# State space stage of a four-stage kernel: side steps at other places between the scan units, in two PSUM banks in turn

## Time and profile before

| | |
|---|---|
| time, median of 3 executions | 1583.13 us (1581.77 to 1611.63) |
| profiled execution: its time | 1586.98 us |
| profiled execution: span of the slowest core (8 cores: 1575.3 to 1585.2) | 1585.2 us |
| mean granted TensorE clock, median of die 0 and die 1 | 0.917, 0.909 |
| busy over the span: PE, DVE, ACT, POOL | 1285.7, 1059.7, 643.7, 583.6 us |
| state space scans on DVE in the stretch 90 to 340 us (L712 and L706) | 54, 39 and 17, with mean 1280, 1221 and 1246 ns |
| mult on DVE in the same stretch (L690) | 92, mean 676 ns |

### The profile page before, as it was taken

How to read it: one execution, slowest core, us unless ns; L and a number is a source line. 1 busy time by engine, 2 the same in 40 slices (tenths; PEclk the granted TensorE clock), 3 DMA queues, 4 the chain that set the end, 5 groups by cost and what they waited for, 6 DMA issues and landing times.

```text
span 1585.2 us, 16737 instructions; the slowest of 8 cores (1575.3 to 1585.2 us)
## 1 busy us (share of the span) xinstructions
PE 1285.7 (81%) x5108; PEld 524.5 (33%) x5146; DVE 1059.7 (67%) x1445; ACT 643.7 (41%) x1031; POOL 583.6 (37%) x347
## 2 busy tenths in 40 slices
PE   4788798753689899999999999995379995599699
PEld 1233233231323333333333333334124433122257
DVE  1788889948788676767777778875387732685112
ACT  5565766521223322322323232423226674157522
POOL 1556566721195555555564644550120000000000
PEclk9889999975799999999999999999679998689879
DMA  3447666520101201010101020100451000400000
GB/s 105 110 121 139 136 150 143 160 62 7 32 24 33 56 16 35 11 40 1 45 6 39 9 74 1 39 20 1 111 129 65 2 2 27 96 1 1 1 0 7
DMA packets 47796, 81.60 MB, mean 51 GB/s; under 512 B 10208, under 2 KB 17000, under 8 KB 47176
## 3 DMA queue, kind: packets, MB, share of 16 engines
q1 hardware_dynamic: 47712, 80.54, 20.6%
HBM read 68.47 MB, written 8.13 MB: 48 GB/s over the span
## 4 chain that ended last, share of the span: by engine, by line
PE 51%; DVE 13%; ACT 7%; issue 7%; POOL 2%; SPq 2%; DMA 2%; another core or an unknown queue 1%; DVEq 0%; POOLq 0%; ACTq 0%
PE ps L1340 7%; PE ps L1295 7%; PE ps L1313 7%; PE ps L1274 5%; PE ps L2289 4%; PE ps L2261 4%; PE ps L2242 3%; ACT shared L1465 3%; DVE n_MX L2423 3%; PE ps L2602 2%; PE ps L1267 2%; PE ps L2611 2%; PE ps L1299 2%; DVE s_MX L1637 2%; DVE ps L690 1%
## 5 line engine op out<-in xcount | busy, mean ns | idle before, releaser
L1870 POOL TENSOR_TENSOR s_PA<-s_PA,shared 128x1024 f32<-128x1024 f32 x96 | 229.0, 2385 | 80.0 <-ACT shared L1465 72.5
L1465 ACT ACTIVATE shared<-ps 128x1024 f32<-128x1024 f32 x128 | 130.9, 1024 | 271.3 <-PE ps L1299 268.3
L2423 DVE TENSOR_REDUCE n_MX<-ps 128x1 f32<-128x512 f32 (+1 forms) x320 | 173.1, 601 | 66.7 <-remote 22.0
L748 POOL TENSOR_TENSOR m_PR<-m_HH,m_CS 128x512 f32<-128x512 f32 x128 | 161.3, 1269 | 73.6 <-issue 35.2
L2358 ACT ACTIVATE n_P<-ps 128x512 f32<-128x512 f32 (+2 forms) x320 | 148.2, 535 | 66.8 <-PE ps L2264 43.3
L519 PE MATMUL ps<-m_PR,ident 128*128 128x512 f32 x256 | 143.4, 649 | 15.7 <-POOL m_PR L748 11.8
L1637 DVE TENSOR_REDUCE s_MX<-ps 128x2 f32<-128x1024 f32 x128 | 147.2, 1194 | 3.3 <-PE ps L1283 3.2
L1295 PE MATMUL ps<-s_QK 64*128 64x512 f32 x512 | 140.9, 626 | 6.1 <-DVE XTB L1629 2.4
L1629 DVE TENSOR_TENSOR XTB<-ps,s_GVJ 128x1024 f32<-128x1024 f32 x64 | 78.2, 1223 | 89.4 <-PE ps L1274 88.0
L1340 PE MATMUL ps<-s_OG,s_WO 128*128 128x512 f32 x256 | 127.4, 620 | 0.7 <-DVE s_OUTT L1681 0.5
L1313 PE MATMUL ps<-shared,s_V 128*64 128x512 f32 x512 | 127.3, 619 | 0.0
(11 more groups left out here) (357 smaller groups left out, 2009.0 us busy)
## 6 DMA issues: line engine op xcount, KB each, us to landing
m_CS<-m_rows_c SPq DMA_DIRECT2D x128, 256.0 KB, 4.1
m_BS<-m_rows_c SPq DMA_DIRECT2D x20, 256.0 KB, 6.9
s_WV<-in_s_v SPq DMA_DIRECT2D x8, 512.0 KB, 3.6
s_WO<-in_s_o SPq DMA_DIRECT2D x8, 512.0 KB, 3.9
g_w<-in_g_w SPq DMA_DIRECT2D x2, 2048.0 KB
s_TA<-XTB SPq DMA_DIRECT2D x56, 64.0 KB, 2.3
shared<-n_parts SPq DMA_DIRECT2D x5, 384.0 KB
n_KS<-n_parts SPq DMA_DIRECT2D x5, 384.0 KB
```

The lines of the kernel that those rows point to most:

```text
L748: g.tensor_tensor(self.PR[n % 4][:, :], self.HH[n % self.NHH][:, :], self.CS[n % self.NCS][:, :], ALU.mult).then_inc(self.prod_done, 1)
L1465: s.activation(self.P[g % 4], ps, ACT.Exp).then_inc(*r.take(step))
L1870: g.tensor_tensor(PA, PA, P, ALU.add).then_inc(self.add_done, 1)
L2423: v.tensor_reduce(self.MX[:, q, hh, hp, t:t + 1], r.ap((*step, hh))[:, 0:width], AX.X, ALU.max).then_inc(*r.take((*step, hh)))
```

```diff
--- before.py
+++ after.py
@@ -249,33 +249,47 @@
             self.__setattr__(name, ctx.enter_context(nc.semaphore("m_" + name)))
 
 
-    SIDE = 5
+    SIDE = {("rows", 0): 5, ("post", 0): 4, ("dt", 1): 5, ("soft", 1): 5, ("in", 0): 4, ("in", 1): 5, ("bc", 0): 4,
+            ("dt", 0): 5, ("soft", 0): 5, ("in", 2): 4, ("in", 3): 5}
+
+    def side(self, step):
+        return self.SIDE[step[0], step[2] if len(step) > 2 and step[0] != "post" else 0]
 
     def sides(self, n):
 
-        at = {}
+        at = {i: [] for i in range(2 * self.NS)}
         if n > 0:
-            at[1] = [("gate", n - 1, 1)]
-            at[3], at[4] = [("post", n - 1)], [("post_t", n - 1)]
-        at[5], at[6] = [("dt", n, 1)], [("dt_t", n, 1), ("ln", n, 1)]
-        at[8], at[9] = [("soft", n, 1)], [("soft_t", n, 1)]
-        at[17] = [("gate", n, 0)]
+            at[2] += [("gate", n - 1, 1)]
+            at[4] += [("post", n - 1)]
+            at[6] += [("post_t", n - 1)]
+        at[5] += [("dt", n, 1)]
+        at[6] += [("dt_t", n, 1)]
+        at[7] += [("ln", n, 1)]
+        at[9] += [("soft", n, 1)]
+        at[11] += [("soft_t", n, 1)]
+        at[18] += [("gate", n, 0)]
         if n + 1 < len(self.items):
             x = n + 1
             if self.items[x][1] == 0:
-                at[0] = [("norm", x)]
-                at.setdefault(1, []).append(("rows", x))
-                at[2] = [("rows_t", x)]
-            at[11], at[12] = [("in", x, 0)], [("in_t", x, 0)]
-            at[14], at[15] = [("in", x, 1)], [("in_t", x, 1), ("silu", x, 0)]
-            at[17] += [("bc", x)]
-            at[18], at[19] = [("bc_t", x)], [("c_out", x), ("dt", x, 0)]
-            at[20] = [("bc_mid", x), ("bc_res", x)]
-            at[21] = [("bc_lo", x), ("dt_t", x, 0), ("ln", x, 0)]
-            at[23], at[24] = [("soft", x, 0)], [("soft_t", x, 0)]
-            at[25], at[26] = [("in", x, 2)], [("in_t", x, 2)]
-            at[27], at[28] = [("in", x, 3)], [("in_t", x, 3)]
-            at[30] = [("silu", x, 1)]
+                at[0] += [("norm", x)]
+                at[1] += [("rows", x)]
+                at[3] += [("rows_t", x)]
+            at[11] += [("in", x, 0)]
+            at[13] += [("in_t", x, 0)]
+            at[14] += [("in", x, 1)]
+            at[16] += [("in_t", x, 1), ("silu", x, 0)]
+            at[18] += [("bc", x)]
+            at[19] += [("bc_t", x)]
+            at[20] += [("c_out", x)]
+            at[21] += [("bc_sub", x), ("dt", x, 0)]
+            at[22] += [("bc_mid", x)]
+            at[23] += [("bc_res", x), ("dt_t", x, 0)]
+            at[24] += [("bc_lo", x), ("ln", x, 0)]
+            at[25] += [("soft", x, 0)]
+            at[26] += [("in", x, 2)]
+            at[27] += [("soft_t", x, 0), ("in_t", x, 2)]
+            at[28] += [("in", x, 3)]
+            at[30] += [("in_t", x, 3), ("silu", x, 1)]
         return at
 
     def first(self):
@@ -284,7 +298,7 @@
                 (("in", 0, 0), 0), (("in_t", 0, 0), None),
                 (("in", 0, 1), 1), (("in_t", 0, 1), None), (("silu", 0, 0), None),
                 (("in", 0, 2), 2), (("in_t", 0, 2), None), (("in", 0, 3), 0), (("bc", 0), 1), (("in_t", 0, 3), None),
-                (("silu", 0, 1), None), (("bc_t", 0), None), (("c_out", 0), None), (("dt", 0, 0), 2), (("dt_t", 0, 0), None),
+                (("silu", 0, 1), None), (("bc_t", 0), None), (("bc_sub", 0), None), (("c_out", 0), None), (("dt", 0, 0), 2), (("dt_t", 0, 0), None),
                 (("bc_mid", 0), None), (("bc_res", 0), None), (("ln", 0, 0), None), (("bc_lo", 0), None),
                 (("soft", 0, 0), 0), (("soft_t", 0, 0), None)]
 
@@ -346,12 +360,12 @@
                 out.extend([("scan", m), ("prod", m)])
                 if m >= self.LAG:
                     out.append(("sum", m - self.LAG))
-                for step in sides.get(i, []):
-                    put(step, self.SIDE)
+                for step in sides[i]:
+                    put(step, self.side(step) if step[0] in self.IN_PSUM else None)
         for m in range(total - self.LAG, total):
             out.append(("sum", m))
         for step in (("gate", N - 1, 1), ("post", N - 1), ("post_t", N - 1)):
-            put(step, self.SIDE)
+            put(step, self.side(step) if step[0] in self.IN_PSUM else None)
         return out, place
 
     def by_pool(self, m):
@@ -671,7 +685,7 @@
                 ins.then_inc(self.norm_done, 1)
             elif kind == "others":
                 self.stats(v, own, 1, 2, 2 - 1)
-            elif kind == "bc_t":
+            elif kind == "bc_sub":
                 fill = "bc", n
                 v.wait_ge(self.bc_hi, n + 1)
                 if n > 0:
```

## The result

The changed kernel takes 1565.06 us (median of four executions), the kernel before 1583.13 us in its first three executions and 1586.26 us with one more beside the changed one. The ratio is 0.9857, with a 95% interval of 0.982 to 0.9894: 1.4% faster, 22.6 us of 1583.13 (interval 17 to 28). Some executions are slow whatever the kernel (one of the changed kernel's, 1660.14 us, in which the cores of one die show a clock of 0.84), and ratios are taken from the fast ones alone.

The account below looks back on a forecast made before the run. VectorE was taken to set the pace where the change acts. Savings of 9, 5.5 and 6.5 us make 21, less 2 for TensorE: 1583 less 19 is 1564 us, range 1554 to 1580.

Parts of the forecast that it names:

- VectorE sets the pace, so its waits show in full: State space stage: VectorE, busy 43.8 to 48.1 of 50 us, has little slack, so nearly all saved waits shorten the stage.
- The gates, 9 of 10.2 us: VectorE's waits ahead of the gates, 10.2 us: each gate waits one unit longer, which was to save 9 us.
- U, 5.5 of 7.1 us: VectorE's waits ahead of U, 7.1 us: two units later saves 5.5; the first U, before the loop, stays.
- The residue, 6.5 of 6.8 us: VectorE's waits ahead of the projected rows' residue, 6.8 us: standing two units later was to save 6.5 us.
- 2 us off for TensorE: At the convolutions, TensorE's backlog comes nearer to the scans, same work in less time: 2 us off the saving.
- The 5.9 us for GpSimd's product stay: VectorE's waits for GpSimd's product in the other kind of unit, 5.9 us, were to remain unchanged.
- The three waits: VectorE's waits ahead of gates, U and residue, of which the change was to save 21 us together.
- The way to the other side: At seven changes of half, late U and dt delay first decays, 3.6 us each: 25 us lost against 21, about 1587 us.

## Why the prediction was right

The prediction was 1564 us with a range of 1554 to 1580, and 1565.06 us was measured.

**The main cause.** VectorE's reading steps stand further behind the steps that fill their tiles. Its waits ahead of three steps, the gates, the making of U and the residue of the projected rows, were 21.5 us of the 275 us of the stage (medians of eight cores) and are 1.8 us now; all its idle time fell from 29.5 to 6.8 us, and the time by 22.6 us (by the ratio, 17 to 28). The kernel before with these three steps alone moved, and what has to keep its order with them, ran in its one bank at 0.9887 of its time with 2.7 us of these waits. The second bank alone, at the old places, ran at 1.0012.

**VectorE sets the pace, so its waits show in full.** Right. The stage became 24.9 us shorter for 22.7 us of idle time less. About 1.2 us of the rest are the second subtraction of the residue, whose three runs in the loop take 3.9 us in all where they took 5.0. The later stages hardly changed, as forecast: the median core's span is 26.2 us shorter, 24.9 of it in this stage.

**The gates, 9 of 10.2 us.** Nearly right. 7.6 us went in the median core (9.4 to 1.8), and with the gates alone put back behind their old units 9.4 us came back and the ratio went from 0.986 to 0.993. TensorE still catches up with its sums right ahead of a gate (1.88 us for four matmuls in a row, 2.22 before), yet VectorE waits 0.17 us there where it waited 2.15: it only has something else to do meanwhile.

**U, 5.5 of 7.1 us.** The size was that of the slowest core: the median core waited 4.1 us, and all of it went (two cores keep 0.9 and 1.1). The reason for keeping 1.6 back was wrong, as the first U, at 44 us, lies ahead of the stretch in which the 7.1 us were counted. Of the two units that the prediction gives U one is new: it stands two units behind its fill, where it stood one. That was enough for waits of up to 1.9 us.

**The residue, 6.5 of 6.8 us.** Right: all 7.2 us of the median core went, and 0.8 us ahead of the second subtraction with them. With the first subtraction alone put back behind the copies 6.7 us returned.

**2 us off for TensorE.** This step was too large. TensorE, with the same work in less time, was to come nearer to the scans. VectorE's waits for the rows of B that TensorE spreads ("dbx") and for decays grew by 0.4 us in the median core (2.13 to 2.56), all of it behind the convolutions of the first quarter of the stage in that trace. With all side steps in one bank at the new places these waits were 5.8 us, and 2.1 us more stood ahead of gates and U. So the second bank, to which the prediction gave no term, earns nothing by itself (1.0012), and by the traces saves about 5 us of waits once tiles are held longer; the times, 0.9874 with one bank and 0.9857 with two, don't settle it.

**The 5.9 us for GpSimd's product stay.** Not shown, and mis-stated as a fixed size. This wait, in the units whose product GpSimd makes from rows that a DMA brings, was 6.0 us in the median core before, 1.5 and 4.0 us in two traces of the changed kernel, and 3.1 to 11.6 in the other kernels, with 0.9 to 24.3 us between the cores of one execution. It goes with when the DMA lands, 4.9 us after its issue (median) on the core with 0.9 us and 7.1 us on one with 20.3, and neighbouring cores have it together. The median landing times of the eight cores were 4.8 to 7.0 us before and 4.3 to 6.1 in the changed kernel's two traces. Whether the change lowers it was not settled.

**How near the total came** is in part luck. The three waits gave 19.7 us where 21 were forecast, TensorE cost 0.4 where 2 were taken off, and in the first trace GpSimd's product gave 4.4 us and the second subtraction 1.2 us, for which the forecast had nothing. The first two errors cancel to within 0.3 us; the other two make the 24.9 us of the trace out of the forecast's 19.

**The way to the other side**, first decays late at each change of half (25 us), did not happen: the only wait for a decay is the 0.9 us ahead of the first scan of the stage, before and after. The kernel with the three readers alone moved, in one bank, shows a small form of it, 4.0 us in three waits for decays that stand behind Silu in ScalarE's list. In the changed kernel Silu stands one unit later, behind that decay.

## What to carry to other kernels

Where engines go through one list of steps in order, a step that reads right behind its fill makes its engine wait for the whole chain of the other engine, once for each time it occurs; if that engine sets the pace, put independent work between them (here one or two units of 1.9 us for waits of up to 3.1 us, of which 1.8 us in all are left). The gain can be estimated beforehand as the sum of the named waits of the pacing engine, taken over all cores and not from the slowest alone (7.1 us for U there, 4.1 in the median), and each moved reader can be judged by its own line. A tile that waits longer holds its bank longer: here the second bank was worth nothing before, and about 5 us of waits by the traces afterwards, which the times don't confirm.

## What the runs showed of the hardware that was not expected

The second subtraction of the residue, 64 x 512 from two tiles in SBUF, takes from 0.69 to 1.8 us, and in the two cases here the length goes with what GpSimd does. The kernel before (timeline):

```profile
240.80 1.27 POOL L748 TENSOR_TENSOR m_PR<-m_HH,m_CS 128x512 f32<-128x512 f32 x1 [0.57 <-issue]
240.96 1.65 DVE L684 TENSOR_TENSOR m_T<-m_T,m_BC 64x512 f32<-64x512 f32 x1 [0.30 <-ACT m_BC L603]
```

The changed kernel, at its last occurrence:

```profile
220.42 0.69 DVE L698 TENSOR_TENSOR m_T<-m_T,m_BC 64x512 f32<-64x512 f32 x1
220.81 1.43 POOL L755 TENSOR_TENSOR m_HH<-XTB,m_BS 128x512 f32<-128x512 f32 x1 [0.86 <-DMA m_BS<-m_rows_c]
```

Begun 0.16 us behind GpSimd's product, VectorE's subtraction ends at 242.61, 0.54 us after the product. Begun 0.39 us ahead of it, it takes 0.69 us, and the product takes 1.43 in place of 1.26 us, the median of that line. The Trainium skill, in "SBUF — State Buffer", section "Who interferes with whom", says that a VectorE instruction with two SBUF inputs contends with a GpSimd instruction that reads SBUF; the section "SBUF: two separate sides" of the same page says that the one that starts first keeps the port pair for its whole instruction. The trace agrees for VectorE as the second, with 1.65 us. For GpSimd as the second it agrees in direction only: 0.30 us of VectorE's instruction were left, and the product took 0.16 us more.

TensorE's clock did not suffer from denser work: in the stretch 173 to 298 us the granted clock was 0.93 to 0.99 on the eight cores before, and 0.98 to 1.00 in the changed kernel. Why was not tested.

The landing time of the same 256 KB broadcast load, 4.9 us on one core and 7.1 us on another in the same execution (medians), and its going by neighbouring cores, stayed without a cause.
